# A graph layer in 67 batches of three dense and three gathered edge groups, where there were 57 of three and four

## What was changed

`NBT` goes from 57 to 67 batches and `KP` from four to three windows a batch. So 201 groups are dense and 202 are gathered; `KEEN` = 202 - 3 x 67 = 1 window is left to be made ahead of batch 0, where it was four. Windows come after every fourth step (steps 3, 7 and 11 of the 12 of a batch), picks and indices at steps 0, 4 and 8, the window's addition at steps 1, 5 and 9. Since three windows a batch fall on two buffers in turn, the loop of `batches` now does two batches a turn, 32 turns, with batch 0 ahead and the last two behind. Three index sets are kept instead of four, and POOL's loop does six groups a turn, 33 turns and four groups behind. The combined sums move from bank 5 to bank 7, and the two waits between windows and `combine` go. The tables' transposes have 73 columns of rest instead of 43 and lie in other banks.

```diff
-NBT = 57
+NBT = 67
 DENSE = NBT * GB
-KP = 4
+KP = 3
 NPG = G - DENSE
+KEEN = NPG - KP * NBT
...
-    ps_comb = ps[:, 5, P:2 * P]
+    ps_comb = ps[:, 7, 0:P]
...
-            with eng.Fori(0, NBT - 2) as i:
+            with eng.Fori(0, (NBT - 3) // 2) as i:
+                for c in (1, 2):
+                    for h in range(2):
+                        unit(2 * i + c, i, c, h, False, False)
+                    done(2 * i + c)
+            for c in (NBT - 2, NBT - 1):
                 for h in range(2):
-                    unit(i + 1, h, False, False)
-                done(i + 1)
...
+        def gathered_in(b, i, c, h, step):
+            k = (6 * h + step) // 4
+            n = KEEN + KP * c + k
+            return KEEN + KP * b + k, n % 2, 3 * i + n // 2, n % 3
...
-                pe.wait_ge(comb_added, combs)
...
-                    if i % 3 == 2:
-                        window(KP * b + KP + 2 * h + i // 3, i // 3, 2 * b + h + 2, b + 1)
+                    if (6 * h + i) % 4 == 3:
+                        n, s, turn, _ = gathered_in(b, pair, c, h, i)
+                        window(n, s, turn)
...
-                pe.wait_ge(win_added, KP * b + 2 * KP + 1)
...
-            window(0, 0, 0, 1)
             pe.wait_ge(sel_done, 5)
...
-            pe.wait_ge(cols_put, 8)
+            pe.wait_ge(cols_put, 9)
             pe.wait_ge(placed, 3)
-            window(1, 1, 0, 1)
+            for n in range(KEEN):
+                window(n, n % 2, n // 2)
             for i in range(CB):
                 count(i, i)
-            window(2, 0, 1, 1)
-            window(3, 1, 1, 1)
             batches(pe, unit, combine)
...
-                    if i % 3 == 0:
-                        picks(n + i // 3, i // 3)
-                        if not (last and h):
-                            indices(n + i // 3 + 2, (2 * h + i // 3 + 2) % 4)
-                    if i == 1:
-                        add_window(n - 1, 1, b + 1 if h or first else b)
-                    if i == 2 and h == 0 and not first:
+                    if step % 4 == 0:
+                        picks(n, s)
+                        if not (last and step == 8):
+                            indices(n + 1, (t + 1) % 3)
+                    if step % 4 == 1:
+                        add_window(n - 1, 1 - s, b + 1 if h or i == 5 or first else b)
+                    if step == 2 and not first:
                         add_rows(b - 1, n)
-                    if i == 4:
-                        add_window(n, 0, b + 1)
...
             picks(0, 0)
-            indices(2, 2)
-            picks(1, 1)
-            indices(3, 3)
+            indices(1, 1)
...
-            add_window(0, 0, 1)
-            picks(2, 0)
-            indices(4, 0)
-
             dve.wait_ge(turned, 1)
...
-            add_window(1, 1, 1)
-            picks(3, 1)
-            indices(5, 1)
             for i in range(CB):
                 hots(i, 0, 0, i)
-            add_window(2, 0, 1)
             batches(dve, unit, lambda b: None)
...
-                with pool.Fori(0, NPG // 4) as i:
-                    for t in range(4):
-                        gather_parts(pool, 4 * i + t, t, 2 * i + t // 2)
+                with pool.Fori(0, NPG // 6) as i:
+                    for t in range(6):
+                        gather_parts(pool, 6 * i + t, t % 3, t % 2)
+                for n in range(NPG - NPG % 6, NPG):
+                    gather_parts(pool, n, n % 3, n % 2)
```

More of the change, by code:

```diff
@@ L55 @@
 ZEROED = 48
-BIG = 33082
+BIG = 33084
 WORK = 11808
@@ L260, in setup_stages @@
     bounds = m.spare[0:1, 224:224 + 2 * DENSE]
-    limits = m.spare[0:1, 600:602]
+    limits = m.spare[0:1, 630:632]
     flag_f = work[0:1, 5900:5901]
@@ L1497, in dense_loads, with gather_parts @@
             sp.wait_ge(y_in[1], 16)
-        def gather_parts(pool, n, t, turn):
+        def gather_parts(pool, n, t, s):
             pool.wait_ge(gidx_done, ready(n, 0))
@@ L1504, in gather_parts @@
                 nc.gpsimd.indirect_dma_start(
-                    out=m.grow[t % 2][:, 3 * D * j:3 * D * j + 3 * D], out_offset=None, in_=m.y_parts[:, :],
-                    in_offset=bass.IndirectOffsetOnAxis(ap=m.gidx[t][:, j:j + 1], axis=0)).then_inc(gathered[t % 2], 16)
+                    out=m.grow[s][:, 3 * D * j:3 * D * j + 3 * D], out_offset=None, in_=m.y_parts[:, :],
+                    in_offset=bass.IndirectOffsetOnAxis(ap=m.gidx[t][:, j:j + 1], axis=0)).then_inc(gathered[s], 16)
         def dense_products(pe):
@@ L1511, in dense_products, with window @@
             pe.sem_inc(comb_made, 1)
-            def window(n, s, turn, combs):
+            def window(n, s, turn):
                 pe.wait_ge(gathered[s], 128 * turn + 128)
@@ L1535, in count, with unit @@
                           skip_group_check=True).then_inc(cnt_made, 1)
-            def unit(b, h, first, last):
+            def unit(b, pair, c, h, first, last):
                 u = 2 * b + h
@@ L1565, in dense_products @@
             pe.wait_ge(digits, 10)
-            for a, banks, tail in ((m.turn[0], 0, ps[:, 4, :]), (m.turn[2], 2, ps[:, 6, :])):
+            rest = DENSE - P
+            for a, wide, tail in ((m.turn[0], (0, 1), (4, 7)), (m.turn[2], (2, 3), (5, 6))):
                 for t in range(J):
[L1568 to L1571, removed]
+                    pe.transpose(ps[:, wide[t // 4], P * (t % 4):P * (t % 4) + P], a[:, P * t:P * t + P], m.ident[:, :])
+                    last = pe.transpose(ps[:, tail[t // 4], rest * (t % 4):rest * (t % 4) + rest],
+                                        a[0:rest, GE + P * t:GE + P * t + P], m.ident[0:rest, 0:rest])
             last.then_inc(turned, 1)
-            pe.wait_ge(cols_put, 8)
+            pe.wait_ge(cols_put, 9)
             pe.wait_ge(placed, 3)
-            window(1, 1, 0, 1)
+            for n in range(KEEN):
+                window(n, n % 2, n // 2)
             for i in range(CB):
                 count(i, i)
-            window(2, 0, 1, 1)
-            window(3, 1, 1, 1)
             batches(pe, unit, combine)
@@ L1723, in dense_hots @@
             rest = DENSE - P
[L1724 removed]
             nc.vector.tensor_copy(lo_tab[:, :, 0:P], ps[:, 0:2, :].rearrange("p k (t g) -> p (k t) g", t=4)).then_inc(cols_put, 1)
[L1726 removed]
+            for k, bank in enumerate((4, 7)):
+                nc.vector.tensor_copy(lo_tab[:, 4 * k:4 * k + 4, P:DENSE],
+                                      ps[:, bank, 0:4 * rest].rearrange("p (t g) -> p t g", t=4)).then_inc(cols_put, 1)
             for t, (w, _) in enumerate(FIRST):
[L1728 to L1729 removed]
                 out = m_tab.rearrange("p (k t) g -> p t k g", t=4)[:, t, :, :]
[L1731 to L1733 removed]
+                nc.vector.tensor_scalar(out[:, :, 0:P], ps[:, 2:4, P * t:P * t + P], float(-HALF * w), None, ALU.add)
+                nc.vector.tensor_scalar(out[:, :, P:DENSE], ps[:, 5:7, rest * t:rest * t + rest], float(-HALF * w), None,
+                                        ALU.add).then_inc(cols_put, 1)
             for v in m.cnt:
```

28 lines of the change are left out of this document (14 added, 14 removed).

## The computation

```python
xw = x @ W
deg = segment_sum(ones_like(dst), dst, num_segments=N)
dinv = where(deg > 0, rsqrt(deg), 0.0)
norm = dinv[src] * dinv[dst]
msg = xw[src] * norm[:, None]
out = segment_sum(msg, dst, num_segments=N) + b
# then batch norm, relu, residual and layer norm
```

## The kernel as it stood

| | us |
|---|---|
| median of three runs | 9237.99 (9237.7 to 9241.23) |
| the profiled execution, its own time | 9238.26 |
| its span, first to last instruction | 9236.5 |
| filter layer and node update, up to about | 6643 |
| graph layer, 6643 to 9066 | 2423 |
| norm and store, from 9066 | 170 |

### Its profile

One profiled execution on the slowest core, in us unless ns is written; L12 is line 12 of the kernel. 1 busy time (PEld: TensorE's weight loads), 2 busy tenths in 40 slices (PEclk: granted clock), 3 DMA queues, 4 the chain that ended last, 5 costly groups with the idle time before them and its releaser, 6 DMA issues. The chain is left out here.

```text
span 9236.5 us, 170683 instructions
## 1 busy us (share of the span) xinstructions
PE 5857.3 (63%) x45794; PEld 3977.4 (43%) x45794; DVE 5990.5 (65%) x18699; ACT 2841.2 (31%) x4623; POOL 7009.1 (76%) x5303
## 2 busy tenths in 40 slices
PE   5656555655665565566556565545477787777775
PEld 3434444434444443444444344433355555555552
DVE  2777777777777777777777777763455555555554
ACT  2333333333333333333333333323322222222224
POOL 2788888888888888888888888883477777777771
PEclk5666666666666666666666666665599999999996
DMA  4333333333333333333333333332422222222222
GB/s 155 30 30 31 31 30 31 30 31 30 31 30 31 31 30 31 30 31 30 31 30 31 31 30 31 30 28 85 132 75 76 76 76 76 76 76 77 76 75 75
DMA packets 785265, 462.11 MB, mean 50 GB/s; under 512 B 621864, under 2 KB 735252, under 8 KB 784474
## 3 DMA queue, kind: packets, MB, share of 16 engines
q0 software_dynamic: 556608, 301.40, 28.5%
q1 hardware_dynamic: 219372, 145.20, 5.6%
q10 hardware_dynamic: 9246, 15.06, 0.5%
HBM read 301.15 MB, written 160.10 MB: 50 GB/s over the span
## 5 line engine op out<-in xcount | busy, mean ns | idle before, releaser
L1029 POOL DMA_INDIRECT agg_tab<-big x3224 | 5000.3, 1551 | 1002.7 <-issue 910.1
L1504 POOL DMA_INDIRECT big<-y_parts,big x1856 | 1811.5, 976 | 612.5 <-issue 603.7
L883 DVE TENSOR_SCALAR_CACHE_REDUCE big<-ps,big 128x512 bf16<-128x512 f32 x806 | 2006.5, 2489 | 111.9 <-PE ps L752 70.4
L752 PE MATMUL ps<-big 2*128 2x512 bf16 x806 | 471.6, 585 | 2395.1 <-DVE big L883 2395.1
L752 PEld LDWEIGHTS ps<-big 2*128 2x128 bf16 x806 | 78.8, 98 | 2603.9 <-DVE big L883 2603.2
L1588 ACT CAST big<-ps 128x980 bf16<-128x980 f32 x684 | 667.0, 975 | 1678.9 <-PE ps L1534 1677.9
L928 DVE TENSOR_SCALAR big<-big,trash 128x8 uint32<-128x8 f32 x403 | 93.5, 232 | 1532.0 <-DMA agg_tab<-big 1531.1
L1546 PE MATMUL ps<-big 128*128 128x384 bf16 x5586 | 1041.5, 330 | 0.0
L914 DVE SCALAR_TENSOR_TENSOR big<-ps,srcF,big 128x128 bf16<-128x128 f32 x3224 | 931.8, 344 | 0.0
L1640 DVE TENSOR_SCALAR big<-big,dstF 128x343 bf16<-128x343 f16 (+2 forms) x2736 | 827.6, 334 | 128.4 <-PE ps L1534 121.1
L739 PE MATMUL ps<-big 128*128 128x128 f32 x3224 | 835.4, 441 | 0.0
(11 more groups left out here) (226 smaller groups left out, 9429.7 us busy)
## 6 DMA issues: line engine op xcount, KB each, us to landing
big<-in_edge_attr SPq DMA_DIRECT2D x403, 128.0 KB
agg_tab<-big POOLq DMA_INDIRECT x3224, 3.2
big<-y_parts,big POOLq DMA_INDIRECT x1856
big<-h_parts SPq DMA_DIRECT2D x403, 48.0 KB
agg_tab<-big POOLq DMA_DIRECT2D x12, 1056.0 KB, 7.7
big<-agg_tab SPq DMA_DIRECT2D x100, 125.0 KB
big<-y_parts SPq DMA_DIRECT2D x2, 4704.0 KB, 33.3
y_parts<-big SPq DMA_DIRECT2D x25, 375.0 KB
```

The source lines that it names most:

```text
L752: pe.matmul(ps_dst, m.split[:, :], drow[s][:, 512 * q:512 * q + 512], start=True, stop=True).then_inc(dst_out, 1)
L883: nc.vector.tensor_scalar(pick[s].rearrange("w (j e) -> w e j", j=J)[:, half * q:half * q + half, :], ps_dst.rearrange("w (e j) -> w e j", ...
L1029: nc.gpsimd.indirect_dma_start(out=m.agg_tab[k][:, :], out_offset=bass.IndirectOffsetOnAxis(ap=sidx[s][:, j:j + 1], axis=0), in_=summed[s] ...
L1504: nc.gpsimd.indirect_dma_start(out=m.grow[t % 2][:, 3 * D * j:3 * D * j + 3 * D], out_offset=None, in_=m.y_parts[:, :], in_offset=bass.Ind ...
```

## Expected

POOL's gathers were taken to bound the graph layer, 10.345 us a group. From 9238.26 us: -310 for 30 groups, +16 for two more groups not yet made at POOL's start, +9 for pace, giving 8953.1 us; range 8920 to 9040.

## Timing with the edit

Run time went down by 3.3%.

The changed kernel takes 8939.46 us (median; 8935.2 to 8941.27), the kernel before 9239.61 beside it: a ratio of 0.9674, 95% interval 0.9662 to 0.9685. That is 3.3% faster; 8953 was forecast, within a range of 8920 to 9040. The profiled execution took 8938.42 us, its span 8936.5.

A forecast was written before the change was run, and what follows sets the result against it.

The forecast's parts named there:

- the head: Layer's start, ahead of batch 0: reordered work lets group 2 start at 6697.4 us, bounds -6 to +6.
- the pace: POOL's gathers in the loop: their excess over the median grows with DVE's busy share, +9 us, bounds 0 and +38.
- 30 groups fewer: POOL in the graph layer: 30 gathered groups less at 10.345 us each, -310.4 us.
- a batch on PE without waits: PE's time for a batch with three windows if no gather were late: 28.4 us, against 31.0 on POOL.
- wait of a window, clock: PE in the loop: waits of 0.5 to 1.0 us a window for gathers, granted clock near 1.0.
- the bank: The dense sums' own PSUM bank takes away waits between windows and combines; price nil.
- the bound of 446 us: Most that 1600 gathers could lose if each lost all of a 279 ns DVE pick it meets.
- The dense side as the bound: Rival in the layer's loop: dense work at 33 us a batch sets the time, 9077 us; chance 0.11.
- The stop at the loop's turn: Rival: the doubled loop costs a stop each turn, 9065 us; up to 9 us a turn cost nothing; chance 0.04.
- A gather didn't slow down: Rival on POOL: each gather has 48 ns more excess, +77 us, 9021 us; chance 0.04.
- Packets by the hundred: Sign of a wrong forecast: instruction packets by the hundred in the loop.
- The low clock: Rival: PE's clock stays low in the loop, slower than before, 9560 us at 50% low; chance 0.04.

The follow-up runs named there:

- seven parts in eight: The kernel before with POOL fetching seven of a gathered group's eight parts, the window using the first part twice: 8950.76 us beside 9241.58, ratio 0.9686.

## Looking back

### Why the prediction was right

Measured against its own sum, 8938.42 is 14.7 us below 8953.1. The two larger misses, the head and the pace, point the same way, so neither hides the other:

| step | forecast | measured |
|---|---|---|
| 30 groups fewer, at the pace of before | -310.4 | the pace held, 10.359 against 10.345 us; seven parts in eight give 291 for 295 |
| pace beside a busier DVE | +9 | +2.8 (200 x 0.014) |
| group 2 starts | 6697.4 | 6687.15, 10.25 earlier |
| tail behind the last gather | 177.7 | 179.5, +1.8 |
| a batch on PE without waits | 28.4 | 28.47 |
| DVE in a batch of 31 us | 22.2 | 22.0 (1459.51 / 2058 x 31.06) |
| wait of a window, clock | 0.5 to 1.0 us, near 1.0 | 124.5 / 200 = 0.62 us, 0.99 |
| the bank | 0 | 0 within 0.1% |

**Pace.** The term was mis-sized, and half of its reason fell. It took the excess of the mean gather over the median to be DVE's doing and to grow with DVE's share. The first half agrees with the rows: 947 ns with DVE idle, 975 beside its instructions. The second doesn't: at 57, 71 and 81% the mean is 972, 972 and 968 ns. The Trainium skill, in "SBUF — State Buffer", section "Who interferes with whom", lets a two-port VectorE instruction hold up GpSimd for its whole length. The trace agrees with it in kind, and not with the bound of 446 us worked out from it: beside instructions of 1.23 us a gather of the changed kernel's head took up to 1.2 us more than alone, in its loop up to 0.39, and all 1600 together (972 - 947) x 1600 = 40 us. Which instructions ran in a two-port mode no run shows.

**Head.** Before, the first transpose and DVE's first copy of the tables stood here:

```profile
6668.82 0.33 PE L1568 MATMUL ps<-ident,big 128*128 128x128 f32 x1
...
6678.02 1.99 DVE L1725 COPY srcF<-ps 128x1024 f32<-128x1024 f32 x1 [7.75 <-PE ps L1570]
```

Of the 10.25 us, 4.4 are the layer's own start: the first gather is at 6640.39 where before had 6644.80. Nothing in the change accounts for that; over the eleven profiles of this case it lies between 6640.39 and 6650.29, so this part is chance. Another 5.65 are the tables, put at 0 with bounds of 3: the transposes start 3.0 us sooner after the first gather, take 5.66 us to DVE's first copy instead of 9.20 although they are wider, and the copies take 0.87 us more. The step that failed is the net of 0 for the transposes; why wider ones run faster stays open. From there to group 2 13.4 us passed, for 13.6 worked out, and there was no second stop.

**The rivals.** The dense side as the bound (33 us a batch) fell with 28.47. The stop at the loop's turn is real, and the packets show it on DVE's queue alone; it is 2.2 to 3.0 us, inside the 9 that the prediction gave as free. The Trainium skill, in "Runtime: NRT & Kernel Launch", section "Instruction fetch mechanics", has a taken branch to a block that isn't held stall until it is fetched. The trace agrees, with five packets and a stop in each turn. A gather didn't slow down: 972 ns in the mean, as before. Packets by the hundred had been named as a sign of a wrong forecast: that was too strong, since they come with a stop that is hidden. The low clock didn't come: 0.99, with the waits shrunk as told, and seven parts of eight gave the same 0.99 by shorter waits alone.

### What to carry to other kernels

Where one engine waits for nothing over a whole stage, its count times its pace is the time, and what is taken off it arrives nearly in full (291 of 295 us), until the other side's floor; that floor can be read ahead from a few rows at full clock (28.4 for 28.47 us), and a split is best set by the two prices. When the split is moved again, look at what each moved piece covered: without a window behind the batch's last step, a copy of ScalarE's stood in the chain, and 28 of the 94 us expected waited there. An excess of a mean over a median can come from a neighbour without growing with that neighbour's busy share: set the instructions that ran beside it against those that ran alone.

### What was not expected of the hardware

DVE's loop body of 469 instructions is loaded anew in every turn, in five or six packets of 8 KB, with a stop of 2.2 to 3.6 us on that engine; both depend on where the body lies, in a way that is not explained. A gather that begins 60 to 71 ns after the last of a window's eight picks has begun can take 1.33 us instead of 0.95. And 16 pairs of f32 transposes took 5.66 us to DVE's first copy with rests of 73 rows, at a granted clock of 0.50, where pairs with rests of 43 rows took 9.20 us, the first of them at 1.00.
